# A four-block FFN kernel: gate and up products by Strassen's algorithm, with the factors of the weights formed in the first token block and loaded in the later ones

**Profiler page.** The page is one execution under the profiler, slowest core; times in us unless marked ns, Lnnn a source line. Parts: engine busy times, 40 slices in busy tenths (PEclk is TensorE's granted clock), DMA queues, the critical chain, the costliest instruction groups (busy, mean ns, idle before and its releaser), DMA issues.

```text
span 689.8 us, 11103 instructions
## 1 busy us (share of the span) xinstructions
PE 672.2 (97%) x3363; PEld 560.3 (81%) x3363; DVE 313.8 (45%) x741; ACT 295.7 (43%) x636; POOL 352.9 (51%) x266
## 2 busy tenths in 40 slices
PE   4999999998999999999999999999999999999998
PEld 3877888887888888888888888888888888887776
DVE  5588777646322224622212742232472224234665
ACT  3586553236534425634322654333464333344210
POOL 2366300413886674687676388686548777400000
PEclk9999999999999999999999999999999999999999
DMA  8893551301553444344443244443434434200113
GB/s 295 321 412 128 204 215 61 88 28 51 170 154 110 141 165 153 119 146 144 144 144 124 84 146 145 145 129 96 153 103 156 149 105 119 81 1 1 62 61 123
DMA packets 32898, 92.74 MB, mean 134 GB/s; under 512 B 5552, under 2 KB 6128, under 8 KB 31312
## 3 DMA queue, kind: packets, MB, share of 16 engines
q1 hardware_dynamic: 22160, 60.92, 26.5%
q0 software_dynamic: 10320, 30.94, 13.5%
q10 hardware_dynamic: 368, 0.29, 0.2%
HBM read 82.17 MB, written 9.96 MB: 134 GB/s over the span
## 4 chain that ended last, share of the span: by engine, by line
PE 90%; ACT 4%; DVE 3%; issue 2%; ACTq 1%; DMA 0%; DVEq 0%
PE psD L1478 10%; PE psD L1479 10%; PE psD L1480 10%; PE psG L1478 6%; PE psG L1480 6%; PE psG L1479 6%; PE psU L1480 6%; PE psU L1478 6%; PE psU L1479 6%; PE psD L1561 2%; PE psD L1563 2%; PE psD L1562 2%; PE psG L1485 1%; PE psG L1484 1%; PE psT L1485 1%
## 5 line engine op out<-in xcount | busy, mean ns | idle before, releaser
L617 POOL TENSOR_TENSOR gu_lo<-gu_raw,gu_hi 128x1024 fp32r<-128x1024 f32 x44 | 113.1, 2571 | 101.1 <-ACT gu_hi L698 98.3
L1357 DVE TENSOR_TENSOR act_f<-psU,silu 128x512 f32<-128x512 f32 x44 | 30.4, 692 | 187.4 <-ACT silu L889 99.3
L653 POOL DMA_INDIRECT ab<-in_ab,idx_tab x88 | 86.4, 982 | 20.8 <-issue 17.7
L889 ACT ACTIVATE silu<-psG 128x512 f32<-128x512 f32 x44 | 26.2, 596 | 152.5 <-issue 86.7
L1478 PE MATMUL psD<-act_hi,dn_hi 128*128 128x512 f32 x176 | 69.0, 392 | 0.0
L1479 PE MATMUL psD<-act_lo,dn_hi 128*128 128x512 f32 x176 | 69.0, 392 | 0.0
L1480 PE MATMUL psD<-act_hi,dn_lo 128*128 128x512 f32 x176 | 68.6, 390 | 0.0
L617 POOL TENSOR_TENSOR dn_lo<-dn_raw,dn_hi 128x512 fp32r<-128x512 f32 x44 | 57.4, 1304 | 20.8 <-ACT dn_hi L698 20.8
L1478 PE MATMUL psG<-x_hi,gu_hi 128*128 128x512 f32 x132 | 54.2, 411 | 0.6 <-ACT silu L889 0.6
L656 POOL DMA_INDIRECT ad_raw<-in_ab,idx_down x44 | 45.1, 1024 | 13.4 <-issue 13.4
L1480 PE MATMUL psG<-x_hi,gu_lo 128*128 128x512 f32 x132 | 51.7, 392 | 0.0
(11 more groups left out here) (372 smaller groups left out, 1716.2 us busy)
## 6 DMA issues: line engine op xcount, KB each, us to landing
gu_raw<-in_gu SPq DMA_DIRECT2D x44, 512.0 KB
dn_raw<-in_dn SPq DMA_DIRECT2D x44, 256.0 KB
cond_w_raw<-in_cond_w SPq DMA_DIRECT2D x8, 1024.0 KB, 8.1
x_all<-in_x_t SPq DMA_DIRECT2D x4, 1024.0 KB, 6.7
out_t<-x_all SPq DMA_DIRECT2D x15, 256.0 KB, 2.1
tok<-h_scratch SPq DMA_DIRECT2D x3, 1024.0 KB, 5.5
ab<-in_ab,idx_tab POOLq DMA_INDIRECT x88
kraw<-in_kern SPq DMA_DIRECT2D x1, 1024.0 KB
```

Source lines behind the costliest of these rows:

```text
L617: pool.tensor_tensor(dst, x, hi, ALU.subtract).then_inc(s, 1)
L653: pool.indirect_dma_start(ab[:, par, g, :], None, a["ab"], bass.IndirectOffsetOnAxis(idx_tab[:, NGT * t + g, fc:fc + 1], 0)).then_inc(S[f" ...
L889: act.activation(silu[:], psG[:], ACT.Silu).then_inc(S["silu_s"], 1)
L1357: dve.tensor_tensor(act_f[:], psU[:], silu[:], ALU.mult).then_inc(S["act_f_s"], 1)
```

**Old kernel.**

- median time of three runs: 693.28 us
- span of the profiled execution: 689.8 us
- TensorE matmul busy: 672.2 us (97%), 3,363 instructions
- TensorE weight load busy: 560.3 us (81%), 3,363 instructions
- VectorE busy: 313.8 us (45%)
- ScalarE busy: 295.7 us (43%)
- GpSimd busy: 352.9 us (51%)
- chain that ended last: PE 90%, ACT 4%, DVE 3%
- moved by DMA: 92.74 MB, 134 GB/s over the span

**Task.**

```python
def lora_add(base, inp, A, B):
    Ab = A[layer_idx][lora_indices]
    Bb = B[layer_idx][lora_indices]
    t = jnp.einsum('bri,bni->bnr', Ab, inp)
    return base + jnp.einsum('bor,bnr->bno', Bb, t) * SCALE
gate = lora_add(jnp.einsum('bnh,fh->bnf', x, W_gate), x, A_gate, B_gate)
up = lora_add(jnp.einsum('bnh,fh->bnf', x, W_up), x, A_up, B_up)
act = jax.nn.silu(gate) * up
down = lora_add(jnp.einsum('bnf,hf->bnh', act, W_down), act, A_down, B_down)
```

**Change tried.** Gate and up of a chunk form a matrix of two by two blocks (gate and up by first and second half of the features), and the tokens one as well (halves of the features by halves of the block). In the first block gate and up are made as before, and VectorE forms four sums of the weights (S1 to S4), splits the weights and the sums, and the seven factors go to a buffer in memory. In the later three blocks the seven split factors are loaded in each step instead of the raw weights, and gate and up are made from seven products of half size (256 columns, two steps of 128 in the contraction, three matmuls each). ScalarE copies four intermediate sums out of PSUM, and VectorE makes the four quarters of gate and up of them. At each change of block four sums of the tokens (T1 to T4) are formed and split. The low parts of the weights move from GpSimd to VectorE; buffers and semaphores are laid out anew.

```diff
+U_A11, U_S1, U_A12, U_S2, U_S4, U_A22, U_S3 = range(UNITS_W)
+B11, B21, B12, B22, T1, T2, T4, T3 = range(2 * UNITS_X)
+X_OF = (B11, T1, B21, T2, B22, T4, T3)
+STORED = 4 * 16
...
+        factors = [sb(f"factors{k}", [P, 2, UNITS_W, 2 * P], F32R) for k in range(2)]
-        ab = sb("ab", [P, 2, NGT, STAB], F32)
+        ab = sb("ab", [P, NGT, STAB], F32)
...
+        factors_dram = nc.dram_tensor("factors", [NF, P, 2, UNITS_W, 2 * P], F32, kind="Internal").ap()
...
+            def store_factors(fc, n, par):
+
+                sp.wait_ge(S["gu_lo_s"], 2 * (n + 1))
+                hi_lo = plain[par][:].bitcast(F32).rearrange("p k (u n) -> p k u n", n=2 * P)
+                sp.dma_start(place(fc)[:, :, 0:2], hi_lo[:, :, 0:2]).then_inc(S["factors_out"], 16)
+                sp.dma_start(place(fc)[:, :, 2:3], hi_lo[:, :, 3:4]).then_inc(S["factors_out"], 16)
+                sp.dma_start(place(fc)[:, 0, 3:], sums_hi[:].bitcast(F32)).then_inc(S["factors_out"], 16)
+                sp.dma_start(place(fc)[:, 1, 3:], sums_lo[:].bitcast(F32)).then_inc(S["factors_out"], 16)
+
+            def load_factors(fc, par):
+                alone(sp)
+                sp.dma_start(factors[par][:].bitcast(F32), place(fc)).then_inc(S[f"factors_in{par}"], 16)
...
+            def add_weights(n):
+
+                one = [gu_raw[:, q * 2 * P:(q + 1) * 2 * P] for q in range(4)]
+                s1, s2, s4, s3 = (gu_sum[:, k, :] for k in range(len(SUMS)))
+                dve.wait_ge(S["gu_in"], 16 * (n + 1))
+                dve.wait_ge(S["factors_out"], STORED * n)
+                dve.wait_ge(S["gu_lo_s"], 2 * n)
+                dve.tensor_tensor(s1, one[2], one[3], ALU.add).then_inc(S["gu_add"], 1)
+                dve.tensor_tensor(s3, one[0], one[2], ALU.subtract).then_inc(S["gu_add"], 1)
+                dve.wait_ge(S["gu_add"], len(SUMS) * n + 1)
+                dve.tensor_tensor(s2, s1, one[0], ALU.subtract).then_inc(S["gu_add"], 1)
+                dve.wait_ge(S["gu_add"], len(SUMS) * n + 3)
+                dve.tensor_tensor(s4, one[1], s2, ALU.subtract).then_inc(S["gu_add"], 1)
...
+            def plain_body(t):
+                def step(fc, n, m, par):
+                    low_ad(n, par)
+                    if not last(fc):
+                        add_weights(n + 1)
+                        low_plain(n + 1, 1 - par)
+                    low_dn(n, par)
+                    if not last(fc):
+                        low_sums(n + 1)
+                    low_bu(1 - par, n + 1)
+                    columns(dve, fc, t, taken, placed)
+                    dve.wait_ge(S["silu_s"], n + 1)
+                    dve.wait_ge(S["up_ps"], n + 1)
+                    dve.wait_ge(S["act_lo_s"], n)
+                    dve.tensor_tensor(act_f[:], psU[:], silu[:], ALU.mult).then_inc(S["act_f_s"], 1)
+                    low_act(n, par)
+                    late(fc, t, taken)
...
+            def sum_t(t, k, at):
...
+                for i in range(GI):
+                    own = slice(i * ITEM_T, (i + 1) * ITEM_T)
+                    one, other = ((x(0, 1, i), x(0, 0, i)), (x(1, 1, i), t_one[:, :, own]),
+                                  (x(1, 0, i), t_two[:, :, own]), (x(1, 1, i), x(0, 1, i)))[k]
+                    dve.tensor_tensor(T_SUM[k][:, :, own], one, other, ALU.subtract).then_inc(S["xt_sum"], 1)
+
+            def late(fc, t, taken):
+                if t < NTB - 1:
+                    if last(fc, 1):
+                        sum_t(t + 1, 0, taken)
+                    if last(fc):
+                        sum_t(t + 1, 1, taken)
+                        sum_t(t + 1, 2, taken)
...
+            def final(dst, k, bank, n):
+
+                dve.wait_ge(S["l_ps"], 4 * (n - NF) + (0, 1, 2, 3)[k] + 1)
+                dve.wait_ge(S["snap_s"], 4 * (n - NF) + (1, 3, 4, 2)[k])
+                dve.tensor_tensor(dst, bank[:, 0:GT], snap[:, (0, 2, 3, 1)[k], :], ALU.add
+                                  ).then_inc(S["fin_s"], 1)
...
+            def keep(k, ps, place):
+                act.wait_ge(S["u_ps"], place)
+                act.activation(snap[:, k, :], ps[:, 0:GT], ACT.Copy).then_inc(S["snap_s"], 1)
...
+            def unit(u, par):
+
+                ps = (psG, psU, psX, psG, psU, psX, psG)[u][:, 0:GT]
+                for k in range(2):
+                    mm = product(ps, [factors[par][:, q, FACTOR_OF[u], k * P:k * P + P] for q in range(2)],
+                                 both(xt_hi, xt_lo, al, X_OF[u], k, al), k == 0 and u not in (U_S2, U_S4, U_S3), False)
+                mm.then_inc(S["u_ps"], 1)
...
+                    pe.wait_ge(S[f"factors_in{par}"], 16 * (m - 5 + par))
+                    pe.wait_ge(S["fin_s"], 4 * q)
+                    unit(U_A11, par)
+                    started(1)
+                    unit(U_S1, par)
...
+                    unit(U_A12, par)
...
+                    lora(0, 0, psX)
+                    pe.wait_ge(S["snap_s"], 4 * q + 1)
+                    started(2)
+                    unit(U_S2, par)
+                    pe.wait_ge(S["snap_s"], 4 * q + 2)
+                    unit(U_S4, par)
+                    lora(0, 1, psU)
+                    started(3)
+                    pe.wait_ge(S["fin_s"], 4 * q + 1)
+                    unit(U_A22, par)
+                    pe.wait_ge(S["snap_s"], 4 * q + 3)
+                    started(4)
+                    unit(U_S3, par)
...
+                    lora(1, 0, psX)
...
+                        down(1 - par, n, isinstance(fc, int) and fc == 1, False, {0: lora_last, 1: turn_next})
```

More of the change, by code:

```diff
@@ L69 @@
 LINE = 128
+UNITS_W = 7
+UNITS_X = 4
+SNAPS = 4
+U_A11, U_S1, U_A12, U_S2, U_S4, U_A22, U_S3 = range(UNITS_W)
+B11, B21, B12, B22, T1, T2, T4, T3 = range(2 * UNITS_X)
+X_OF = (B11, T1, B21, T2, B22, T4, T3)
+SUMS = (U_S1, U_S2, U_S4, U_S3)
+FACTORS = (U_A11, U_A12, U_A22) + SUMS
+FACTOR_OF = tuple(FACTORS.index(u) for u in range(UNITS_W))
+STORED = 4 * 16
 CONST_W = {
@@ L572, in load_second @@
+            for n in range(NF):
+                plain_step(n, n, n // 2, n % 2)
             def load_second():
@@ L582, in body, with load @@
             def body(t):
[L583 to L597, removed]
+                def load(fc, n, m, par):
+                    load_dn(fc, n)
+                    if t == 1 and isinstance(fc, int) and fc == 0:
+                        sp.wait_ge(S["up_ps"], NF)
+                    if not last(fc) or t < NTB - 1:
+                        sp.wait_ge(S["u_ps"], UNITS_W * (n - NF))
+                        load_factors(fc + 1 if not last(fc) else 0, 1 - par)
+                    if isinstance(fc, int) and fc == 0 and t == NTB - 1:
+                        sp.wait_ge(S["tg_ps"], NTB)
+                        sp.dma_start(wf_raw[:], a["wf"]).then_inc(S["late_in"], 16)
+                chunks(sp, t, load, 1, 2)
+            for t in range(1, NTB):
                 if t == 1:
@@ L658, in rows, with low_t @@
                                         ).then_inc(S[f"ad_in{par}"], 16)
[L660 to L692, removed]
+            def low_t(t):
+                for k, u in enumerate((T1, T2, T4, T3)):
+                    pool.wait_ge(S["xt_hi_s"], 4 * (t - 1) + k + 1)
+                    low(xt_lo[:, u], T_SUM[k][:], xt_hi[:, u], S["xt_lo_s"])
+            fixed_a(0)
+            rows(0)
+            rows(1)
+            for n in range(NF * NTB):
+                t, fc = divmod(n, NF)
+                if n + 2 < NF * NTB:
+                    rows(n + 2)
+                if fc == 1:
+                    fixed_b(t)
+                if last(fc, 1) and t < NTB - 1:
+                    fixed_a(t + 1)
+                if last(fc) and t < NTB - 1:
+                    low_t(t + 1)
         @block.scalar
@@ L844, in high_first, with high_t @@
                     high(first_hi[:, half, i:i + ITEM_T], x_all[:, half, bass.ds(col, ITEM_T)], S["x1_hi_s"])
+            def high_t(t, part):
+                for k in part:
+                    u = (T1, T2, T4, T3)[k]
+                    if t > 1 and k == 0:
+                        act.wait_ge(S["u_ps"], UNITS_W * NF * (t - 1))
+                    act.wait_ge(S["xt_sum"], GI * (4 * (t - 1) + k + 1))
+                    high(xt_hi[:, u], T_SUM[k][:], S["xt_hi_s"])
             def high_tg(t, k):
@@ L891, in step @@
                     high(act_hi[:, par, :], act_f[:], S["act_hi_s"])
[L892 to L897 removed]
+                    if last(fc, 3):
+                        high_bd(t)
+                chunks(act, t, step, 1, 3)
@@ new lines, in plain_body, with body, step @@
+                close(t, taken)
+                return placed
+            def body(t, put):
+                taken, placed = [], []
+                def step(fc, n, m, par):
+                    first = isinstance(fc, int) and fc == 0
+                    u = UNITS_W * (n - NF)
+                    if first:
+                        high_ad(n, par)
+                    keep(0, psG, u + U_A11 + 1)
```

(151 more changed lines are left out.)

476 lines of the change are left out of this document (251 added, 225 removed).

**Forecast.** The prediction took TensorE to bound the kernel, busy throughout the four blocks. Its sum was 693 - 15 (products) + 18 (first block) + 6 (block changes) = 702 us; it forecast 701 us, range 683 to 717.

**Outcome.** The kernel now needs 13.1% more time.

The changed kernel takes 785.36 us (median of four runs, 779.84 to 788.58) against 693.5 us: 1.131 times the time before, 95% interval 1.126 to 1.137. The profiled execution took 779.84 us with a span of 778.0 us.

The account below looks back on a forecast made before the run.

Parts of the forecast that it names:

- The seven products: Gate and up of a chunk: 42 matmuls of 256 columns at 0.12 us, 5.04 us against 5.56 before.
- The 15 us they should give: Gain on TensorE from the half-size products: 0.4 to 0.5 us a chunk, in 33 chunks about 15 us.
- The first block, 18 us: Cost in the first block's ten chunks: 27 us lost to waiting on stores, less some hidden part, counted as 18 us.
- one loop, the store's: First block: store landing, 8 us, then VectorE's additions and low parts, 4.5 us; 12.5 us against a chunk of about 9.8.
- a lead: First block: about 6 us taken off the 27 us that ten chunks were expected to lose.
- The changes of block, 6 us: Three block changes: token sums on VectorE ahead of the ranks' low parts, some 2 us each reaching TensorE, 6 us.
- The strongest way to the other side: First block: if a store lands in 5 us, its loop fits within a chunk, nothing is lost, about 684 us.

**Why the prediction was too low, though its direction held.**

It forecast 701 us within 683 to 717; the kernel takes 785.36 us. The main cause of the 92 us is not TensorE's work but what it waits for, and the lower clock behind the waits: in the profile 43 us are lost in the first block and 39 us at the three changes of block. Of these 82 us TensorE's waits are some 56 us (25.4 in the first block, 7.4, 11.6 and 11.2 at the changes; at a change of the kernel before they were 0.4). The direction came out as forecast, with a chance of only 0.55 given to it, but by other sizes: 24 us of cost against 15 of gain were summed, and 82 against about 1 were measured in these stretches.

- **The seven products.** The prediction took 0.12 us for a matmul of 256 columns and 0.4 to 0.5 us a step. Right: the six matmuls of the first product start from 457.71 on and the next product at 458.43 (rows further below), 0.12 us each, and a step away from a block's ends takes 9.36 us against 9.76 (these two act_lo starts, from the timeline of the kernel after):

```profile
372.05 0.69 DVE L1087 TENSOR_TENSOR act_lo<-act_f,act_hi 128x512 fp32r<-128x512 f32 x1 [0.49 <-ACT act_hi L773]
...
381.41 0.69 DVE L1087 TENSOR_TENSOR act_lo<-act_f,act_hi 128x512 fp32r<-128x512 f32 x1 [0.47 <-ACT act_hi L773]
```

- **The 15 us they should give.** Nine steps of each later block against nine of before: 87.4, 89.0 and 85.4 us against 87.9, 87.6 and 87.5, about 1 us in all. This term failed: of its 33 steps these are 27, the other six lie in the changes of block, and the last steps of the first two of these blocks give most of the gain back (11.4, 9.9 and 10.0 us, then 12.9, 9.9 and 10.0). In one of these steps ScalarE splits the down-LoRA rows ahead of the snapshots, and TensorE waits 1.78 us for the bank behind a snapshot. That is read from the trace; with the register loads moved, such steps stayed at 9.7 to 10.9 us, and what lengthens the others is open.

- **The first block, 18 us.** This term failed: it was 43 us. The prediction saw one loop, the store's, and took 12.5 us for it, which was near: with the other loop opened a step took 12.1. But it took off 9 us for a lead and for steps partly hidden, of which nothing showed. And it left out a second loop of nearly the same length: the gather of the LoRA rows had lost its second buffer, its release (VectorE's low part of these rows) stood behind the sums in VectorE's queue, and started beside the stores it landed in 5.2 us instead of 3.0. Together they made a step of 13.8 us. With no stores a step was still 11.5 us; with the release moved first and the stores kept, 12.1; with both, 9.65, with TensorE busy throughout. So neither loop alone is the cause: shortening one leaves the other. They also lengthened each other: with the stores kept and the release moved first, the gather landed in 3.5 us and the last store in 4.8 instead of 5.7. The Trainium skill, "DMA: Bandwidth & Descriptors", section "Queues, rings and completion order", says that each DMA engine takes turns between the queues that have work, packet by packet. The trace agrees so far as both queues went on at once and the gather took longer beside the stores, 5.2 us against 3.0 without them.

- **The changes of block, 6 us.** This failed by more: 39 us. The prediction counted the token sums ahead of the tokens' low parts, some 2 us of it on TensorE at each change. It put the register loads, the bank that the third product shares with the LoRA rows, and the clock at nothing. The timeline of VectorE and TensorE at the second change shows them, with two stretches of TensorE at the end (length, TensorE and weight load, VectorE, ScalarE and GpSimd busy, granted clock, DMA share and rate):

```profile
440.75 0.69 DVE L1087 TENSOR_TENSOR act_lo<-act_f,act_hi 128x512 fp32r<-128x512 f32 x1 [0.70 <-ACT act_hi L773]
444.30 1.18 DVE L1490 TENSOR_TENSOR t_two<-x_all,t_one 128x64 f32<-128x64 f32 x8 [2.86 <-issue]
445.69 1.17 DVE L1490 TENSOR_TENSOR t_four<-x_all,t_two 128x64 f32<-128x64 f32 x8 [0.21 <-DVE t_two L1490]
446.78 3.32 DVE L1087 TENSOR_TENSOR xt_lo<-x_all,xt_hi 128x128 fp32r<-128x128 f32 x16
...
451.55 0.55 PE L1727 MATMUL psX<-xt_hi,at_hi 128*128 128x256 f32 x1 [6.57 <-DVE at_lo L1087]
...
453.82 0.41 PE L1728 MATMUL psX<-xt_lo,at_hi 128*128 128x256 f32 x1
...
457.71 0.28 PE L1727 MATMUL psG<-xt_hi,factors 128*128 128x256 f32 x1
...
458.43 0.28 PE L1727 MATMUL psU<-xt_hi,factors 128*128 128x256 f32 x1
...
459.15 0.27 PE L1995 MATMUL psX<-const,ad_raw 128*128 128x128 f32 x1
...
460.25 1.16 DVE L1490 TENSOR_TENSOR t_one<-x_all 128x64 f32 x8
...
462.27 0.29 DVE L1087 TENSOR_TENSOR ad<-psX,ad 128x128 fp32r<-128x128 f32 x1 [0.86 <-ACT ad L773]
...
462.62 0.58 PE L1727 MATMUL psX<-xt_hi,factors 128*128 128x256 f32 x1 [3.20 <-DVE ad L1087]
```

```profile
451.50:454.40 2.90, 2.85 (x13) 2.88 (x14) 1.08 (x2) 1.67 (x3) 1.68 (x2) 0.50 0.00 0
...
462.60:468.00 5.40, 5.38 (x25) 5.38 (x26) 1.30 (x3) 1.09 (x3) 0.83 (x1) 0.50 0.13 41
```

VectorE stands 2.86 us loading registers, makes the sums for 2.4 us, and only then starts the low parts that the ranks need; TensorE waits 6.57 us. The ranks then begin with matmuls 0.21 us apart, where 0.12 is the distance at full clock. After them two products run, and the third needs the bank from which the LoRA rows must be read first; that read stands in VectorE's queue behind the ranks' low parts and the sum T3 (t_one again, at 460.25), and ScalarE's half of it behind the split of that sum, 3.20 us more. So 11.6 us of this change are waits and, by an estimate from the distances between starts, 3.6 us the lower clock, of 14.8 us more than before. Before, gate and up had two other banks to themselves, and TensorE went on with twelve matmuls of 512 columns while that bank was read. Taking the token sums and their splits out of the second and third change gave 18 us; moving the register loads out of the way gave 12 us (7 us between the profiled executions); with both of these, the stores left out and the release moved first, the kernel still took 719.3 us, and these two changes 30.1 and 31.8 us. The first change, 36.0 us, was not tested by itself: there TensorE waits 2.1 us ahead of the ranks and 3.2 us ahead of the third product.

- **The clock.** It was no term of the sum. Before, it was granted at full in every stretch; after, 0.83 at the second and third change and 0.89 in the first block, each time after TensorE had stood idle. By an estimate from the distances between starts it cost some 11 us in the first block and 11 us at the three changes. The Trainium skill, "TensorE: Matmul & The Clock Gate", section "What's actually happening", says that the slow clock is the default and that activity releases it, with the two levels 1.2 and 2.4 GHz. The trace agrees: after the 6.57 us of waiting, matmuls of 256 columns start 0.21 us apart at a granted clock of 0.50, and 0.12 us apart from 454.60 on. A wait alone does not settle it here: with the stores left out and the release moved first, the same wait of 3.2 us was followed by a granted clock of 1.00.

- **The start of the first block**, 6 us, was not in the sum: TensorE waits 7.0 us there between 140 us and the first act_lo, against 2.4 us before, and the first sums and splits of the weights stand on VectorE and ScalarE. Seen in the trace, not tested.

- **The strongest way to the other side**, a store that lands in 5 us and a time of 684, with nothing lost in the first block, was wrong even for no store at all: that kernel takes 758.8 us, and its first block 115.4 us against 94.8.

**What to carry to other kernels.**

Where a change gives TensorE a little less to do, count first what it puts between TensorE's instructions: here 0.4 us a step stood against waits of some microseconds. When buffers are cut to make room, look for the new loop that the cut closes, and count it beside the loop that the change plainly adds; two loops of like length hide each other, and a step here came back to TensorE's pace only with both taken away. Serial work on another engine at a seam (sums, register loads, reading a bank) cost TensorE twice here, once as a wait and once in the matmuls at the lower clock behind it (11.6 and 3.6 us at one change).

**What the runs showed of the hardware.**

A gather of the LoRA rows took 5.2 us to landing when it started beside stores of 1,792 KB a step, 3.5 us with the same stores when it started earlier in the step, and 3.0 us without them. Loading eight token places into registers left VectorE standing 2.86 us at the end of one step, which is as much as four operations of 128 x 512. At a granted clock of 0.50 matmuls started 0.21 us (256 columns) and 0.43 us (512 columns) apart, against 0.12 and 0.23 us at 1.00.
